# A mixture of experts inside a fused transformer layer: from every expert for every row to rows scattered to per-expert lists and run in blocks of 128

## What was changed

The experts' matmuls leave the tile loop. In it stays the gate; a tile's rows are ranked among the rows of their experts (two matmuls against masks and counts, ps_u), each row gets 8 positions in a list in DRAM (xs, a region of 2,176 rows for each of 32 experts, 1,156 bytes a row: the normalised row, its 32 weights, its number), and GpSimd scatters the 128 rows 8 times with an indirect DMA, each waiting until the one before has landed. The residual of a tile is stored to the first of four accumulators in DRAM; the other three are zeroed, and the first 128 rows of each list are filled with padding, at the start. Behind the last tile come tables (which expert and which rows each of 160 blocks has), then 40 groups of 4 blocks: SyncE loads an address and a block of 128 rows, TensorE transposes it, loads the 8 offsets of the experts' weights into registers, multiplies with gate and up (192 columns, two chunks), transposes and multiplies down (256 columns); VectorE picks and applies the row's weight; GpSimd adds each block's rows to its accumulator with an indirect DMA that adds, one after the other in each accumulator. At the end the four accumulators are read back, summed and stored. The other edits in the diff rename semaphores and reuse buffers; the weights are laid out anew.

```diff
-EG = 4
-GW = EG * F
-G = E // EG
-GC = GW // P
+GU = 2 * F
+SPAN = B * L + P
+NBLK = B * L * K8 // P + E - 1 + 1
+QB = 4
+NG = NBLK // QB
+XW = D + E + 1
+SLOTS = E * SPAN
+ROWS = B * L + P
+ACCS = QB
...
+ORDER = ["kv", "trm", "lg", "trb", "qc", "kt", "qup0", "bc", "qup1", "xp", "rk", "z", "sx0", "conv0", "sc0", "sx1",
+         "sc1", "rc0", "sx2", "conv1", "conv2", "rc1", "sx3", "decay", "pt0", "sx4", "conv3", "cth", "sx5", "pt1", "xh",
+         "sx6", "pv", "scan", "sx7", "ln1", "scanT", "so", "ln3", "wide", "ao", "ln2"]
...
+LAST_ORDER = ["trm", "lg", "rk"] + [f"sx{k}" for k in range(K8)]
...
+            def keep(t):
+                sp.wait_ge(x2_ready, t + 1)
+                sp.dma_start(accs[0][bass.ts(t, P), :], x2[:]).then_inc(s_x2, 16)
...
+            sp.dma_start(r_sb[:], routes).then_inc(s_route, 16)
             load(1)
+            load(2)
+            sp.wait_ge(pad_made, 3)
+            for e in range(0, E, 8):
+                sp.dma_start(xs.rearrange("(e r) w -> r e w", e=E)[0:P, e:e + 8, :],
+                             pad_row[:].unsqueeze(1).to_broadcast([P, 8, XW])).then_inc(s_pads, 16)
             sp.wait_ge(s_value_ev, NP_)
-            sp.dma_start(w1_flat, w1).then_inc(s_wmoe, 16)
-            load(2)
+            sp.dma_start(wgu_flat, wgu).then_inc(s_wmoe, 16)
+            sp.dma_start(w2_sb[:], w2).then_inc(s_wmoe, 16)
+            for acc in accs[1:]:
+                sp.dma_start(acc.rearrange("(r p) n -> p r n", p=P),
+                             pad_row[:, 0:D].unsqueeze(1).to_broadcast([P, ROWS // P, D])).then_inc(s_zeros, 16)
+            sp.dma_start(accs[0][B * L:ROWS, :], pad_row[:, 0:D]).then_inc(s_zeros, 16)
             with sp.Fori(2, T - 1) as n:
+                keep(n - 2)
                 load(n + 1)
-                store(n - 2)
-            store(T - 3)
-            store(T - 2)
-            store(T - 1)
-            sp.wait_ge(s_store, 16 * T)
+            keep(T - 3)
+            keep(T - 2)
+            keep(T - 1)
+            sp.wait_ge(scattered, 16 * K8 * T)
+            sp.wait_ge(tables, 1)
+            for k in range(NG):
+                if k >= 3:
+                    sp.wait_ge(xt_done, k - 2)
+                    sp.wait_ge(picked, 4 * (k - 2))
+                for q in range(QB):
+                    at = sp.value_load(row_i[0:1, k * QB + q:k * QB + q + 1], min_val=0, max_val=SLOTS - P)
+                    sp.dma_start(x_blk[:, k % 3, q, :], xs[bass.ds(at, P), :]).then_inc(s_blk[k % 3], 16)
+            for a in range(ACCS):
+                sp.wait_ge(added[a], 16 * NG)
+            for c in range(T // QB):
+                if c >= 2:
+                    sp.wait_ge(s_store[c % 2], 16 * (c // 2))
+                for a in range(ACCS):
+                    sp.dma_start(parts[:, c % 2, a], accs[a][c * QB * P:(c + 1) * QB * P, :]
+                                 .rearrange("(q p) n -> p q n", p=P)).then_inc(s_part[c % 2], 16)
+            for i in range(2):
+                sp.wait_ge(s_store[i], 16 * (T // QB // 2))
...
+            def rank(t):
+                if isinstance(t, int) and t == 0:
+                    pe.wait_ge(s_route, 16)
+                pe.wait_ge(csum_ready, t + 1)
+                pe.wait_ge(gate_step, t * GATE + 3)
+                reuse(pe, pos_step, t * POS)
+                mm(ps_u[:, 0:E], route("before"), chosen[:], start=True, stop=False)
+                mm(ps_u[:, 0:E], route("ones"), csum[:], start=False, stop=True).then_inc(rank_done, 1)
...
+            pe.wait_ge(csum_ready, T + 1)
+            mm(ps_g[0:E, 0:1], csum[:], route("ones")[:, 0:1], start=True, stop=True).then_inc(table_done, 1)
+            pe.wait_ge(table_step, 3)
+            mm(ps_g[0:E, 1:2], route("upto_e")[0:E, :], counts[:, 1:2], start=True, stop=True).then_inc(table_done, 1)
+            pe.wait_ge(table_step, 10)
+            for i in range(2):
+                ins = mm(ps[:, i, 0:NBLK], spread[:, i, :], hits[:, 1, :], start=True, stop=True)
+            ins.then_inc(table_done, 1)
+            def x_transpose(k):
+                reuse(pe, xt_copied, k)
+                pe.wait_ge(s_blk[k % 3], 16 * QB * (k // 3 + 1))
+                for q in range(QB):
+                    for c in range(DC):
+                        at = q * D + c * P
+                        ins = nc.tensor.transpose(ps_xT[:, at:at + P], x_blk[:, k % 3, q, c * P:(c + 1) * P], ident)
+                ins.then_inc(xt_done, 1)
+            def expert_offsets(k):
+                return [nc.values_load_multi_w_load_instructions(weight_i[0:1, k, i, :], engines=[mybir.EngineType.PE],
+                                                                 min_val=0, max_val=(E - 1) * width)[1]
+                        for i, width in enumerate((GU, D))]
+            def gate_up(k, at):
+                pe.wait_ge(xt_copied, k + 1)
+                reuse(pe, h_done, k)
+                for q in range(QB):
+                    for c in range(DC):
+                        ins = mm(ps_gu[:, q, 0:GU], x_blkT[:, k % 2, q * D + c * P:q * D + (c + 1) * P],
+                                 wgu_sb[:, c, bass.ds(at[q], GU)], start=(c == 0), stop=(c == DC - 1))
+                ins.then_inc(gu_done, 1)
+            def h_transpose(k):
+                reuse(pe, ht_copied, k)
+                pe.wait_ge(h_done, k + 1)
+                for q in range(QB):
+                    ins = nc.tensor.transpose(ps_hT[0:F, q * P:(q + 1) * P], h[:, k % 2, q, :], ident)
+                ins.then_inc(ht_done, 1)
+            def down(k, at):
+                reuse(pe, y_ready, k)
+                pe.wait_ge(ht_copied, k + 1)
+                for q in range(QB):
+                    ins = mm(ps_out[:, q, :], h_T[:, k % 2, q * P:(q + 1) * P], w2_sb[:, bass.ds(at[q], D)],
+                             start=True, stop=True)
+                ins.then_inc(down_done, 1)
+            pe.wait_ge(s_wmoe, 32)
+            pe.wait_ge(tables, 1)
+            x_transpose(0)
+            at = None
+            for k in range(NG + 1):
+                was, at = at, expert_offsets(k) if k < NG else None
+                if k < NG:
+                    gate_up(k, at[0])
+                if k > 0:
+                    h_transpose(k - 1)
+                if k + 1 < NG:
+                    x_transpose(k + 1)
+                if k > 0:
+                    down(k - 1, was[1])
...
+            def x_copy(k):
+                act.wait_ge(xt_done, k + 1)
+                reuse(act, gu_done, k - 1)
+                fn(x_blkT[:, k % 2, :], ps_xT, ACT.Copy).then_inc(xt_copied, 1)
+            x_copy(0)
+            for k in range(NG + 1):
+                if k < NG:
+                    act.wait_ge(gu_done, k + 1)
+                    reuse(act, gsilu_done, k)
+                    fn(g_th, ps_gu[:, :, 0:F], ACT.Tanh, scale=0.5).then_inc(gth_done, 1)
+                if k > 0:
+                    act.wait_ge(ht_done, k)
+                    reuse(act, down_done, k - 2)
+                    fn(h_T[:, (k - 1) % 2, :], ps_hT[0:F, :], ACT.Copy).then_inc(ht_copied, 1)
+                if k + 1 < NG:
+                    x_copy(k + 1)
+            for c in range(T // QB):
+                act.wait_ge(x3_ready, 2 * c + 2)
+                act.dma_start(out[c * QB * P:(c + 1) * QB * P, :].rearrange("(q p) n -> p q n", p=P),
+                              parts[:, c % 2, 0]).then_inc(s_store[c % 2], 16)
...
+            def send(k):
                 def run(t):
-                    if g == 0:
+                    if k == 0:
+                        if isinstance(t, int) and t == 0:
+                            pool.wait_ge(s_pads, 16 * 4)
+                        else:
+                            pool.wait_ge(scattered, t * K8 * 16)
+                        gp.tensor_copy(x_row[:, XW - 1:], route("token")[:, bass.ds(t, 1)]).then_inc(id_ready, 1)
+                        pool.wait_ge(pos_ready, t + 1)
                         pool.wait_ge(ew_done, t + 1)
-                    pool.wait_ge(gu_prod, t * G + g + 1)
-                    reuse(pool, ht_done, t * G + g - 1)
-                    gp.tensor_tensor(h[:, g % 2, :].rearrange("p (e f) -> p e f", e=EG),
-                                     gu[:, g % 2, :].rearrange("p (e f) -> p e f", e=EG),
-                                     e_w[:, g * EG:(g + 1) * EG].unsqueeze(2).to_broadcast([P, EG, F]), ALU.mult)\
-                        .then_inc(h_done, 1)
+                        pool.wait_ge(ln_out[2], t + 1)
+                        pool.wait_ge(id_ready, t + 1)
+                    else:
+                        pool.wait_ge(scattered, t * K8 * 16 + k * 16)
+                    stand_alone(pool)
+                    pool.indirect_dma_start(xs, bass.IndirectOffsetOnAxis(ap=pos_i[:, k:k + 1], axis=0), x_row[:],
+                                            None).then_inc(scattered, 16)
...
+            pool.wait_ge(s_zeros, 16 * ACCS)
+            pool.wait_ge(s_x2, 16 * T)
```

(164 more changed lines are left out.)

243 lines of the change are left out of this document (113 added, 130 removed), and 3 rows, old and new, of the table ORDER.

## The computation

```python
x = x + xattn(layernorm(x), ctx_2048, itok, ...)
x = x + ssm(layernorm(x), ...)
x = x + ffn(layernorm(x), wg, w1, v1, w2)

def _moe(x, wg, w1, v1, w2):          # E = 32, K = 8, H = 256, F = 96, x is 2048 x 256
    logits = x @ wg.T
    scores = jax.nn.softmax(logits, axis=-1)
    weights, idx = jax.lax.top_k(scores, K)
    weights = weights / jnp.sum(weights, axis=-1, keepdims=True)
    ...
    xs = x[t_s]                                        # rows in the order of their experts
    g = jax.lax.ragged_dot(xs, w1, group_sizes)
    u = jax.lax.ragged_dot(xs, v1, group_sizes)
    h = jax.nn.silu(g) * u
    ys = jax.lax.ragged_dot(h, w2, group_sizes)
    return jnp.zeros((T, x.shape[1]), x.dtype).at[t_s].add(ys * w_s[:, None])
```

## Where the time went without the edit

| what | value |
|---|---|
| time, median of 3 | 1155.61 us (1155.08 to 1159.04) |
| span of the profiled execution | 1158.4 us |
| PE busy | 1055.9 us (91%) |
| PEld busy | 780.1 us (67%) |
| DVE busy | 816.6 us (70%) |
| ACT busy | 426.6 us (37%) |
| POOL busy | 272.7 us (24%) |
| DMA moved | 27.43 MB, mean 24 GB/s |

### Profiler output for the unedited kernel

How to read it: one execution, slowest core, us unless ns; L and a number is a source line. 1 busy time by engine, 2 the same in 40 slices (tenths; PEclk the granted TensorE clock), 3 DMA queues, 4 the chain that set the end, 5 groups by cost and what they waited for, 6 DMA issues and landing times.

```text
span 1158.4 us, 18065 instructions
## 1 busy us (share of the span) xinstructions
PE 1055.9 (91%) x5670; PEld 780.1 (67%) x5670; DVE 816.6 (70%) x1895; ACT 426.6 (37%) x1282; POOL 272.7 (24%) x293
## 2 busy tenths in 40 slices
PE   6677989989898999989899998989999898998998
PEld 5464767667676766767676675767667686766666
DVE  4476876958677695877869587785958778694732
ACT  1324352524425252342525244252523425252321
POOL 0103131221313123131312313131131313122221
PEclk9887999999999999999999999999999999999999
DMA  9330000000000000000000000000000000000000
GB/s 363 130 127 2 19 1 25 1 17 7 0 23 0 23 0 5 18 0 23 0 23 0 9 13 0 23 0 23 0 5 18 0 23 0 10 0 2 5 5 6
DMA packets 13254, 27.43 MB, mean 24 GB/s; under 512 B 3424, under 2 KB 9760, under 8 KB 12576
## 3 DMA queue, kind: packets, MB, share of 16 engines
q1 hardware_dynamic: 13216, 26.94, 6.6%
HBM read 24.84 MB, written 2.10 MB: 23 GB/s over the span
## 4 chain that ended last, share of the span: by engine, by line
PE 49%; DVE 30%; issue 13%; ACT 6%; DVEq 1%; POOL 1%; DMA 0%; ACTq 0%; SPq 0%; POOLq 0%
DVE q_rotary L1202 10%; PE ps_y L795 9%; DVE conv L1305 8%; PE ps_g L772 7%; PE ps_u L772 6%; PE ps L667 5%; ACT probs L893 3%; PE ps L658 3%; PE ps L728 3%; DVE gu L1373 2%; PE ps L743 2%; PE ps_t L785 2%; PE ps L609 2%; DVE probs L1218 2%; PE ps L633 1%
## 5 line engine op out<-in xcount | busy, mean ns | idle before, releaser
L1052 POOL TENSOR_TENSOR h<-gu,e_w 128x384 f32<-128x384 f32 x128 | 107.3, 839 | 507.6 <-DVE gu L1377 507.6
L772 PE MATMUL ps_g<-w_sb,xnT 128*128 128x384 f32 x480 | 185.4, 510 | 20.2 <-DVE gu L1377 19.2
L795 PE MATMUL ps_y<-w_sb,hT 128*128 128x256 f32 x768 | 191.3, 390 | 0.6 <-ACT hT L979 0.6
L772 PE MATMUL ps_u<-v_sb,xnT 128*128 128x384 f32 x480 | 174.4, 486 | 0.0
L795 PEld LDWEIGHTS ps_y<-w_sb,hT 128*128 128x128 f32 x768 | 143.4, 194 | 25.7 <-ACT hT L979 0.8
L972 ACT ACTIVATE g_th<-ps_g 128x384 f32<-128x384 f32 x120 | 58.2, 485 | 253.1 <-PE ps_u L772 253.1
L1202 DVE TENSOR_TENSOR q_rotary<-ps,c_sb 32x512 f32<-32x512 f32 (+1 forms) x192 | 133.0, 693 | 9.9 <-ACT qT L884 4.5
L772 PEld LDWEIGHTS ps_g<-w_sb,xnT 128*128 128x128 f32 x480 | 86.3, 196 | 76.4 <-DVE gu L1377 35.8
L772 PEld LDWEIGHTS ps_u<-v_sb,xnT 128*128 128x128 f32 x480 | 91.4, 190 | 64.0 <-issue 0.6
L1305 DVE SCALAR_TENSOR_TENSOR conv<-xpad,p_sb,conv 128x128 f32<-128x128 f32 (+1 forms) x288 | 132.6, 527 | 0.0
L1373 DVE SCALAR_TENSOR_TENSOR gu<-g_th,ps_g 128x384 f32<-128x384 f32 x120 | 66.0, 550 | 93.0 <-ACT g_th L972 92.5
(11 more groups left out here) (158 smaller groups left out, 1530.2 us busy)
## 6 DMA issues: line engine op xcount, KB each, us to landing
w_sb<-w SPq DMA_DIRECT2D x2, 3072.0 KB, 17.6
ctx_sb<-ctxT SPq DMA_DIRECT2D x16, 256.0 KB, 2.7
v_sb<-v SPq DMA_DIRECT2D x1, 3072.0 KB, 18.1
x_in<-xt SPq DMA_DIRECT2D x16, 128.0 KB, 2.1
x_res<-xt SPq DMA_DIRECT2D x16, 128.0 KB, 2.0
w_sb<-w_o SPq DMA_DIRECT2D x1, 2048.0 KB, 8.7
out<-x SPq DMA_DIRECT2D x16, 128.0 KB, 1.7
win_sb<-w_in SPq DMA_DIRECT2D x1, 1160.0 KB, 11.1
```

The costliest lines, as they stand in the source:

```text
L772: ins = mm(bank[:, 0:GW], xnT[:, 2, c, :], w[:, c, g * GW:(g + 1) * GW], start=(c == 0), stop=(c == DC - 1))
L795: ins = mm(ps_y[:, 0:D], hT[:, g % 2, c, :], w2_sb[:, g * GC + c, :], start=(g == 0 and c == 0), stop=(g == G - 1 and c == GC - 1))
L1052: gp.tensor_tensor(h[:, g % 2, :].rearrange("p (e f) -> p e f", e=EG), gu[:, g % 2, :].rearrange("p (e f) -> p e f", e=EG), e_w[:, g * EG: ...
```

## A guess before measuring

TensorE bounds the old loop, engine chains on a slower clock the new: 62.9 first, 819 for 15 stages, 55 last scan, gate, scatters, 10 tables, 400 groups, 40 read-back; about 1387 us, predicted 1385, range 1230 to 1560.

## On the chip

The kernel now needs 30.4% more time.

The changed kernel takes 1512.99 us (median of 4 runs, 1505.29 to 1515.19) against 1157.14 us for the kernel before (also the median of 4; the 1155.61 us above is that of 3 of them): ratio 1.3044, 95% interval 1.2993 to 1.3095. It is 30% slower. The forecast of 1385 us had the direction and, with 1230 to 1560 us, the range; it was 128 us too low.

What follows compares the result with a forecast made beforehand.

Steps and rivals of the forecast that it cites:

- chains between engines on a slower clock: In the tile loop without experts: waits from engine to engine, not TensorE's remaining work, set the stage, near 54.6 us.
- its clock of 0.74: Granted clock assumed for the loop stage without experts, with TensorE busy 36.6 of 55 us.
- the early stage of 54.6 us: Old kernel's stage from 62.91 to 117.52, with attention and scan but no experts; taken as model for the new stages.
- 15 stages: Tile loop after the change: each stage near 54.6 us, 819 us together, a gain of some 13 us a stage.
- better overlap: In the tile loop: its gain is eaten by GpSimd's eight scatters, each held until the last landed, and the ranking.
- The last scan, gate and scatters: Behind the loop, in series: the last scan, gate and eight serial scatters take 55 us.
- the eight serial scatters: Behind the loop, part of the 55 us: 3.5 us a scatter, against 1.7 for a plain 128 KB store.
- The groups: Behind the loop: 40 groups of four blocks, about 10 us each with 7.5 us of TensorE passes, 400 us together.
- Read-back: At the kernel's end: reading back 8 MB and storing takes 40 us.
- The way to a faster kernel: Stage falls to VectorE's 43 us, groups run at TensorE's 7 us, total 1073 us; chance of faster 0.08.

## Looking back

### Why the change made the kernel slower, and where the forecast was right

**The main cause.** The routed form does less work, but after the loop instead of under it. With the experts taken out of the old kernel, attention, scan and gate alone took 976 us. The dense experts held 639 us of TensorE's busy time (191.3 + 185.4 + 174.4 + 64.4 + 11.7 + 11.6 by their lines) and added only 184 us to the span (1158.4 - 974.5): 58.0 us a stage without them, 68.0 with them. The routed experts need 301 us of TensorE and add 539 us (1513.3 - 974.5). The loop ends 61.5 us earlier than before, and what follows the last attention grew from 89 to 505.5 us: 81.7 to the landing of the last scatter, 10.2 for tables and first blocks, 370.4 for the 40 groups and their adds, 43.2 to read the accumulators back, sum and store. -61.5 + 416.4 is the measured difference of 354.9 us between the two profiled executions.

**Why the loop gained so little.** The forecast said that chains between engines on a slower clock, not TensorE's work, would set the stage without experts. That TensorE's work does not set it was right: in the old kernel without experts the clock fell to 0.74, TensorE and VectorE were each busy 41 of 58.0 us, and 25.2 us a stage of products that nobody reads, put back on TensorE, lengthened it by only 2.7 us. Under them the clock rose to 0.97 and TensorE's other work shrank from 41.3 to 26.8 us. Taking work from TensorE thus cost clock for the work that stayed. The Trainium skill, "TensorE: Matmul & The Clock Gate", Part 1, says that the clock is throttled by default and that activity releases it; the granted clocks of 0.74 without those products and 0.97 with them agree. The clock also moves the stage: without experts, stages of the same instructions took 55.9 us at a clock of 0.79 and 60.1 at 0.69. How much of the 58.0 us it holds stays open, for half of the unread products gave a clock of 0.84 and yet a stage of 63.0 us. The forecast took its clock of 0.74 from a stretch (45 to 100 us) that begins before the early stage of 54.6 us on which it built; in that stage the clock was 0.78.

**The term that was mis-sized.** 15 stages were put at 819 us, from one early stage of 54.6 us that had no mixture in it. They took 944.4. 13 of them were 61.5 us: the old order of steps with the gate took 58.0, ranks, positions and the new order added 1.7, and the scatters 1.8 (the changed loop without scatters took 59.7). The forecast let scatters and ranks cost only what better overlap would give; no such gain shows, and they cost 3.5 us a stage on top of a base 3.4 us above the 54.6. The third stage, 89.4 us, was not foreseen: zeroing three accumulators and padding the lists fill the queue that also brings the tiles' input. Without scatters that stage still took 76.0 us, with the zero fills' issue 45.75 us long ahead of the input load. Of the 126 us between the forecast's sum (1387) and the profiled span (1513.3), the 15 stages are 125; the misses behind the loop (27 us too little for the last scan and gate, 30 too much for the groups) cancel by luck.

**The terms behind the loop.** The last scan, gate and scatters were put at 55 us and took 82. For the eight serial scatters, 3.5 us each was right: they are issued every 3.3 to 3.6 us, 0.97 us on GpSimd and 2.7 to landing, while TensorE and VectorE are nearly idle. What was too small is the other part: of the 55 us the scatters left 27 for the last scan and gate, and these took 55 alone, at a clock of 0.59. The Trainium skill, "DMA: Bandwidth & Descriptors", Anatomy of one DMA (the gpsimd path), gives 2.0 us and bytes / 436e3 for a DMA issued from GpSimd; an estimate from it for 148 KB is 2.3 us, and the trace's 2.7 is a little above. The groups were put at 10 us, 7.5 of it TensorE's passes. They took 8.82: TensorE was busy 7.1 of it, and the rest is mostly register loads, for with constant offsets a group took 7.54 us and the kernel 53 us less. Read-back: 40 forecast, 43.2 measured.

**The way to a faster kernel** was a stage of 43 us, VectorE's own work, and groups of 7 us. With no experts at all the loop's stages averaged 58.0 us, the shortest of them 55.9, with VectorE busy 41.3; the groups took 7.54 us even without register loads. Whether the groups could be hidden under the loop was not tried.

### What to carry to other kernels

Before work is moved out of an overlapped loop, measure the loop without it: what that run saves, not the work's busy time, is the most that the move can win (here 184 us against 639). Work that is cheap by busy time but must wait for the last tile is paid in full, with its chains of small DMAs. An engine that loses work can lose clock on the rest, so its remaining busy time is not read off the old rows (here the same work took TensorE 41.3 us a stage at a clock of 0.74 and 26.8 at 0.97).

### What was not expected of the hardware

- In the loop without experts, half a filler of unread products was dearer than all of it: 63.0 us a stage at a clock of 0.84, 60.7 at 0.97, 58.0 with none at 0.74.
- Without filler the same stage alternated between 55.9 us at a clock of 0.79 and 60.1 us at 0.69.
- An indirect DMA of 128 rows that adds held GpSimd 1.56 us and landed after 3.8 us; one that only writes 0.97 and 2.7 us.
- Eight register loads with their arithmetic stopped TensorE for about 1.7 us a group; with constant offsets the idle time before the products fell from 66.8 to 2.2 us in all.
- Zeroing 6.5 MB of DRAM in three transfers from one repeated SBUF tile occupied SyncE's queue for 45.75 us of issue.
